# Two attention layers with expert networks: the first block's work spread into the second stage

### What is the reference?

```python
x = x + 0.5 * _L0_ffn_ref(_layernorm(x), ...)      # one 128x128 linear map, low-rank part folded in
x = x + _L0_attn_ref(_layernorm(x), ...)           # below
x = x + 0.5 * _L0_ffn_ref(_layernorm(x), ...)
x = x + 0.5 * _L1_ffn_ref(_layernorm(x), ...)      # 32 experts, top 8, and a shared one
x = x + _L1_attn_ref(_layernorm(x), ...)           # 16 heads, weights W + A B / 16
x = x + 0.5 * _L1_ffn_ref(_layernorm(x), ...)

def _L0_attn_ref(hidden, qkv_w, qkv_b, r_w1, r_b1, r_w2, r_b2):   # 16 heads of 8 channels
    q, k, v = heads(hidden @ qkv_w.T + qkv_b)
    scores = sigmoid(sigmoid(relu(hidden @ r_w1.T + r_b1) @ r_w2.T + r_b2))
    # per sequence and head, only the 102 (0.4 * 256) keys with the highest scores are kept
    keep = top_k(scores over keys, 102)
    w = softmax(where(keep, q k^T / sqrt(8), -1e30))
    return w v
```

### What was edited?

The two blocks become one: each engine runs its part of `front` and goes on with its part of the second stage, with added waits where the block's end stood for them. VectorE searches half 0 alone, all 13 rounds, at the end of `front`. Half 1's rounds are placed in the steps: three in step -2, three in step -1, two in each of the steps 0 to 2 and one in step 3. Its mask is turned and its places counted in step 4, in banks of its own. The weight split is cut up: ScalarE does its scalings and casts in six halves, one piece at each of the four score groups of steps -2 and -1 and at the end of the steps 0 to 5; GpSimd makes the low parts in twelve pieces, one per sequence of its loop. The folding of the low-rank parts moves into step -2.

```diff
-        keepT_ps = PS[:, 0, 0:SEQ]...
+        KEEP_BANKS = 1, 5
+        def keepT_ps(h): return PS[:, KEEP_BANKS[h], 0:P]...
+        def ranks_ps(h): return PS[:, KEEP_BANKS[h], SEQ:2 * SEQ]...
...
-                    for r in range(full + 1 + HALF_LAG):
-                        find(0, r), find(1, r - HALF_LAG)
-                        strike(0, r), strike(1, r - HALF_LAG)
+            def search(dve, h, first, last):
+                for r in range(first, last):
+                    find(dve, h, r)
+                    strike(dve, h, r)
+                search(dve, 0, 0, rounds)            # end of front, VectorE
...
-                    for i, (hi, w) in enumerate(zip(his, raws)):     # ScalarE, in front
-                        nc.scalar.mul(w, w, WS).then_inc(s_scaled, 1)
-                        act.wait_ge(s_scaled, i + 1)
-                        nc.scalar.copy(hi[:], w).then_inc(s_split, 1)
+            pieces = [(i, slice(u0, u1)) for i in range(3) for u0, u1 in ((0, 8), (8, UNITS))]
+            def split_high(act, k):
+                if k < 2 * len(pieces):
+                    i, part = pieces[k // 2]
+                    w = raws[i][:, part, :]
+                    ...
+                    if k % 2 == 0:
+                        nc.scalar.mul(w, w, WS).then_inc(s_scaled, 1)
+                    else:
+                        act.wait_ge(s_scaled, k // 2 + 1)
+                        nc.scalar.copy(his[i][:, part, :], w).then_inc(s_split, 1)
...
-                    for i, (hi, lo, w) in enumerate(zip(his, los, raws)):   # GpSimd, in front
-                        pool.wait_ge(s_split, 2 + i)
-                        nc.gpsimd.tensor_tensor(lo[:], w, hi[:], ALU.subtract)
+            def split_low(pool, k):
+                pool.wait_ge(s_split, k // 2 + 1)
+                if k < 2 * len(pieces):
+                    i, part = pieces[k // 2]
+                    part = slice(part.start, part.start + 4) if k % 2 == 0 else slice(part.start + 4, part.stop)
+                    nc.gpsimd.tensor_tensor(los[i][:, part, :], raws[i][:, part, :], his[i][:, part, :], ...
...
             def pe_step(pe, c):
+                if c == 0:
+                    pe.wait_ge(s_lora, 4)
+                    pe.wait_ge(s_places, 2)
                 ...
+                if c == 4:
+                    pe.wait_ge(s_ko, c)
+                    pe_keep(pe, 1)
+                    pe_ranks(pe, 1)
                 scores(1)
                 ...
+                if c == -2:
+                    pe_lora(pe)
...
                 def exps(b):                       # ScalarE
+                    if c < 0:
+                        split_high(act, 4 * (c + 2) + b)
...
                 if 0 <= a + 1 < BATCH:
                     act_xT(act, a + 1)
+                if 0 <= c < 6:
+                    split_high(act, 8 + c)
...
                 reduces(0)                         # VectorE
+                if c == -1:
+                    search_rest(dve, 3, 4)
+                if 0 <= c < 4:
+                    search_rest(dve, 6 + 2 * c, 7 + 2 * c)
...
+                if c == 4:
+                    dve_places(dve, 1)
                 reduces(1)
...
+                if c == -2:
+                    search_rest(dve, 0, 3)
+                    add_lora(dve)
+                if c == -1:
+                    search_rest(dve, 4, 5)
...
                 reduces(2)
+                if c == -1:
+                    search_rest(dve, 5, 6)
+                if 0 <= c < 3:
+                    search_rest(dve, 7 + 2 * c, 8 + 2 * c)
...
+                if c == 3:
+                    dve_keep(dve, 1)
...
                 for b in range(last):              # GpSimd
                     ...
+                    if b <= 12:
+                        split_low(pool, b)
...
-        front()
+        start, side_work = front()
         ...
         with nc.Block() as block:
             @block.tensor
             def _(pe):
+                start[0](pe)
                 kept[0](pe)
                 ...
```

More of the change, by code:

```diff
@@ L35 @@
 B_FFN, B_K, B_V, B_O = range(4)
-HALF_LAG = 4
 def head_of(v, j):
@@ L99, in program, with keepT_ps, ranks_ps @@
         keep = sb("keep", [P, 2, SEQ], F16)
-        keepT_ps = PS[:, 0, 0:SEQ].bitcast(F16).rearrange("p (t r) -> p t r", t=TPB)
+        KEEP_BANKS = 1, 5
+        def keepT_ps(h):
+            return PS[:, KEEP_BANKS[h], 0:P].bitcast(F16).rearrange("p (t r) -> p t r", t=TPB)
+        def ranks_ps(h):
+            return PS[:, KEEP_BANKS[h], SEQ:2 * SEQ].rearrange("p (t r) -> p t r", t=TPB)
         steps16 = sb("steps16", [P, KEEP], F16)
@@ L294, in program @@
         s_split_lo = sem("s_split_lo")
+        s_bd_lo = sem("s_bd_lo")
         s_wl = sem("s_wl")
@@ new lines, in front, with find, strike @@
+            full, rest = divmod(KEEP, 8)
+            def find(dve, h, r):
+                if r == 0:
+                    dve.wait_ge(s_z, h + 1)
+                wait(dve, s_taken[h], r)
+                nc.vector.max(top8[:, h, :], z[:, h, :]).then_inc(s_top[h], 1)
+                if r == full:
+                    dve.wait_ge(s_top[h], full + 1)
+                    nc.vector.memset(top8[:, h, rest:8], NEG).then_inc(s_top[h], 1)
+            def strike(dve, h, r):
+                dve.wait_ge(s_top[h], r + 1 if r < full else full + 2)
+                nc.vector.match_replace(z[:, h, :], top8[:, h, :], z[:, h, :], NEG).then_inc(s_taken[h], 1)
@@ new lines, in front, with front_sp, x_piece @@
+            rounds = full + 1
+            def search(dve, h, first, last):
+                for r in range(first, last):
+                    find(dve, h, r)
+                    strike(dve, h, r)
+            def front_sp(sp):
+                cuts = (0, 2 * TPB, 8 * TPB, TILES)
+                def x_piece(i):
+                    sp.dma_start(X[:, cuts[i]:cuts[i + 1], :], x_dram[:, cuts[i]:cuts[i + 1], :]).then_inc(s_x[i], 16)
+                x_piece(0)
+                for dst, src in early:
+                    sp.dma_start(dst[:], src).then_inc(s_load, 16)
+                sp.wait_ge(s_bias, 1)
+                for row in (0, LO_ROW):
+                    sp.dma_start(bias_raw[row:row + 1], io["biases"]).then_inc(s_bias_in, 16)
+                x_piece(1), x_piece(2)
+                sp.wait_ge(s_const, 1)
+                for dst, src in router_table:
+                    sp.dma_start(dst[:], src).then_inc(s_rload, 16)
+                for dst, src in late:
+                    sp.dma_start(dst[:], src).then_inc(s_late, 16)
+                for dst, name in zip(raws, ("wg", "wu", "wd")):
+                    sp.dma_start(dst, io[name]).then_inc(s_wl, 16)
+                for dst, name in ((wr_raw, "wr"), (m_bg, "bg"), (m_bu, "bu"), (m_bd, "bd"), (m_bds, "bds")):
+                    sp.dma_start(dst[:], io[name]).then_inc(s_wl, 16)
+                sp.dma_start(m_br[:], io["br"].partition_broadcast(P)).then_inc(s_wl, 16)
@@ new lines, in front_pool @@
+            def front_pool(pool):
+                nc.gpsimd.memset(minus_half[:], -0.5).then_inc(s_eps, 1)
+                nc.gpsimd.memset(epsilon[:], EPS).then_inc(s_eps, 1)
+                for s in (s_dT, s_dT_ps):
+                    pool.sem_inc(s, 1)
+                pool.wait_ge(s_eps, 2)
+                for t in range(BATCH + 4):
+                    if t < BATCH:
+                        rstds(pool, t * TPB, TPB, t, t % 2, s_first)
+                    if t >= 4:
+                        b = t - 4
+                        two = slice(b * TPB, (b + 1) * TPB)
+                        rstds(pool, b * TPB, TPB, b, 2 + b % 2)
+                        pool.wait_ge(s_rstd, b + 1)
+                        nc.gpsimd.tensor_tensor(shift[:, two], moments[:, two, 0], rstd[:, two],
+                                                ALU.mult).then_inc(s_product, 1)
+                        pool.wait_ge(s_product, b + 1)
+                        nc.gpsimd.tensor_scalar(shift[:, two], shift[:, two], -1.0, None, ALU.mult).then_inc(s_shift, 1)
+                nc.gpsimd.memset(kv_parts, 0.0).then_inc(s_vzero, 1)
+                nc.gpsimd.memset(vp[:], 0.0).then_inc(s_vzero, 1)
+                nc.gpsimd.memset(mz[:], 0.0).then_inc(s_vzero, 1)
+                nc.gpsimd.memset(w_tok[:, :, 3 * EXPERTS:4 * EXPERTS], 0.0).then_inc(s_vzero, 1)
+                pool.wait_ge(s_vzero, 2)
+                for w in range(2):
+                    ones = vp_pairs.rearrange("p i t g c -> p (i t g) c")[:, :, 24 * w + 2 * HD + w]
+                    nc.gpsimd.memset(ones, 1.0).then_inc(s_vzero, 1)
@@ new lines, in front_dve, with apply_step, read_rows, moments_of @@
+            def front_dve(dve):
+                nc.vector.memset(bias_raw, 0.0).then_inc(s_bias, 1)
+                nc.vector.memset(r_w2pad[:], 0.0).then_inc(s_const, 1)
+                nc.vector.memset(ones16[:], 1.0).then_inc(s_const, 1)
+                def apply_step(b, par, first_tile, ready, transposed, done):
```

(270 more changed lines are left out.)

236 lines of the change are left out of this document (5 added, 231 removed).

### What does the profiler show before the change?

One profiled execution on the slowest core, in us unless ns is written; L12 is line 12 of the kernel. 1 busy time (PEld: TensorE's weight loads), 2 busy tenths in 40 slices (PEclk: granted clock), 3 DMA queues, 4 the chain that ended last, 5 costly groups with the idle time before them and its releaser, 6 DMA issues.

```text
span 1110.5 us, 23908 instructions
## 1 busy us (share of the span) xinstructions
PE 1005.3 (91%) x8787; PEld 503.8 (45%) x8787; DVE 879.3 (79%) x1959; ACT 746.2 (67%) x1235; POOL 598.0 (54%) x754
## 2 busy tenths in 40 slices
PE   6938899998999999999988898988789999999997
PEld 4515455554444444444434444444434444444443
DVE  7767789885887788778878888988847887787875
ACT  3756777775556665666658888888756666666664
POOL 5851376865767766676550211232117566676664
PEclk9958999996999999999989999999969999999999
DMA  8000000003477336743600000000074467544770
GB/s 256 8 1 2 2 3 3 2 2 72 86 152 151 88 85 142 154 100 82 127 1 2 2 2 1 3 2 2 1 154 88 91 141 164 125 102 104 161 163 21
DMA packets 46403, 79.08 MB, mean 71 GB/s; under 512 B 4712, under 2 KB 11696, under 8 KB 45904
## 3 DMA queue, kind: packets, MB, share of 16 engines
q1 hardware_dynamic: 46288, 77.55, 31.6%
HBM read 74.40 MB, written 3.15 MB: 70 GB/s over the span
## 4 chain that ended last, share of the span: by engine, by line
PE 46%; DVE 18%; ACT 12%; POOL 8%; issue 8%; DVEq 0%; POOLq 0%; ACTq 0%
PE PS L2057 6%; PE PS L2058 6%; PE PS L2059 6%; ACT probs L1753 5%; POOL stacks L2232 4%; POOL xn L379 3%; PE PS L1548 3%; DVE probs L2179 3%; PE PS L2077 3%; DVE mz L1844 3%; PE PS L2079 3%; PE PS L2078 3%; DVE hid L2184 3%; PE PS L1517 2%; ACT PS L2145 2%
## 5 line engine op out<-in xcount | busy, mean ns | idle before, releaser
L2232 POOL TENSOR_TENSOR stacks<-hid,hid_hi 128x512 f16<-128x512 f32 x256 | 295.5, 1159 | 205.4 <-ACT hid_hi L2135 205.3
L2145 ACT ACTIVATE PS<-PS,m_bg 128x512 f32<-128x512 f32 x256 | 169.0, 660 | 161.1 <-PE PS L2059 160.7
L2179 DVE TENSOR_TENSOR probs<-PS,w_wide 128x512 f32<-128x512 f32 x256 | 175.8, 687 | 91.4 <-ACT PS L2145 90.6
L2184 DVE SCALAR_TENSOR_TENSOR hid<-PS,m_bu,probs 128x512 f32<-128x512 f32 x256 | 192.3, 751 | 9.0
L2135 ACT CAST hid_hi<-hid 128x512 f16<-128x512 f32 (+1 forms) x272 | 166.0, 610 | 32.8 <-DVE hid L2184 32.1
L1844 DVE TENSOR_REDUCE mz<-PS 128x2 f16<-128x512 f32 x256 | 165.1, 691 | 24.7 <-PE PS L1525 22.2
L1753 ACT ACTIVATE probs<-PS 128x1024 f32<-128x1024 f32 x128 | 131.7, 1029 | 32.9 <-PE PS L1517 32.7
L346 POOL TENSOR_TENSOR var_eps<-moments,epsilon 128x2 f32<-128x2 f32 (+1 forms) x88 | 17.5, 199 | 182.5 <-DVE moments L1873 169.2
L2057 PE MATMUL PS<-x_hi,wg_hi 128*128 128x512 f16 x272 | 103.9, 382 | 3.6 <-DVE probs L2179 3.6
L2058 PE MATMUL PS<-x_lo,wg_hi 128*128 128x512 f16 x272 | 103.8, 381 | 0.0
L2077 PE MATMUL PS<-hid_hi,wd_hi 128*128 128x512 f16 x256 | 97.2, 380 | 7.1 <-POOL stacks L2232 7.0
(11 more groups left out here) (238 smaller groups left out, 1961.0 us busy)
## 6 DMA issues: line engine op xcount, KB each, us to landing
w_wide<-w_scratch SPq DMA_DIRECT2D x128, 512.0 KB, 11.4
out_dram<-X SPq DMA_DIRECT2D x8, 256.0 KB, 16.8
w_wide<-wg_dram SPq DMA_DIRECT2D x1, 1088.0 KB, 7.6
w_wide<-wu_dram SPq DMA_DIRECT2D x1, 1088.0 KB, 9.9
w_wide<-wd_dram SPq DMA_DIRECT2D x1, 1088.0 KB, 10.0
w_scratch<-wT SPq DMA_DIRECT2D x16, 64.0 KB, 1.6
X<-x_dram SPq DMA_DIRECT2D x1, 768.0 KB, 5.2
sel<-sel_dram SPq DMA_DIRECT2D x1, 512.0 KB, 3.8
```

What stands on the lines that cost most here:

```text
L2145: nc.scalar.activation(gate_shared if k == 0 else gate, gate, ACT.Silu, bias=m_bg[0:m, e:e + 1], scale=1.0 / WS).then_inc(s_silu, 1)
L2179: nc.vector.tensor_tensor(gw[:, r, :], PS[:, (cp + k) % 2, :], w_wide[:, cp, k - 1, :], ALU.mult).then_inc(s_gw, 1)
L2184: nc.vector.scalar_tensor_tensor(hid[:, r, :], PS[:, 2 + (cp + k) % 2, :], m_bu[:, e:e + 1], gw[:, r, :], ALU.add, ALU.mult).then_inc(s_hi ...
L2232: nc.gpsimd.tensor_tensor(hid_lo(r), hid[:, r, :], hid_hi[:, r, :], ALU.subtract).then_inc(s_hlo, 1)
```

### How long did it take before?

| | us |
|---|---|
| median of three runs | 1112.88 |
| the profiled execution | 1112.32 |
| its span | 1110.5 |
| TensorE busy | 1005.3 (91%) |
| VectorE busy | 879.3 (79%) |
| ScalarE busy | 746.2 (67%) |
| GpSimd busy | 598.0 (54%) |

### What was expected?

TensorE does the kernel's work but idles 17.39 us before the second stage; 15.5 us gained there, less 5 for rounds, 1 for ScalarE's pieces and 2 for the mask, takes 1112.9 to about 1105.5 us, range 1100 to 1110.5.

### Faster or slower?

The edit saved 0.84% of the run time.

| | before | after |
|---|---|---|
| median, us | 1112.88 (1112.13 to 1113.79) | 1105.32 (1103.01 to 1105.64) |
| ratio to before | | 0.9916, 95% interval 0.9898 to 0.9935 |
| profiled execution, us | 1112.32 | 1105.16 |
| its span, us | 1110.5 | 1102.9 |
| TensorE busy, us | 1005.3 | 1009.0 |

The change makes the kernel 0.8% faster. The engines do the same work, in a few more instructions (23933 against 23908); nearly all that differs lies between 62 and 250 us of the span.

A forecast was written before the change was run, and what follows sets the result against it.

The forecast's parts named there:

- VectorE's search alone as what fills the gap: Before the second stage: in TensorE's 17.39 us of idle time VectorE searches, sitting 9.43 us waiting for half 1's scores.
- the idle stretch and the wait that takes half 0's search: Before the second stage: thirteen rounds of half 0 fit between 49 and 62 us, so it starts at 62.5, not 81.1.
- the head start: Second stage's start to first row maximum: about 13.5 us with three rounds, maximum at 76 us, 15.5 us gained.
- what the rounds give back: Later steps: ten more rounds, about 10 us of VectorE work, half counted as exposed, 5 us.
- the sum: Whole kernel: 15.5 - 5 - 1 - 2 = 7.5 us gained, for head start, rounds, ScalarE's pieces and mask.
- what ScalarE's pieces give back: In the steps: twelve half passes, 12 us in all, fall partly into waits; 1 us exposed.
- GpSimd's pieces: In the steps: GpSimd, busy 2.3 us of 10.7, has room for its pieces; nothing charged.
- the mask of half 1: Seventh step: turning it through TensorE, ScalarE, TensorE and VectorE in series costs 2 us.
- the number: Whole kernel: 1112.9 to about 1105.5 us; chance 0.85 of being faster by over 0.2%.
- The strongest way to slower: In the steps: all ten rounds and 12 us of ScalarE pieces lengthen them, 1119.4 us; chance of slower 0.07.

### Why was the prediction right?

In this part the steps are those of the pipeline, numbered from -2; a step's length runs from its first row maximum (VectorE's first reduction over the attention scores of a sequence) to that of the next step.

**The main cause.** The kernel is 7.6 us faster (1112.88 to 1105.32) because the second stage begins about 19 us earlier, at 62.1 instead of 81.1 us, and reaches its first row maximum 17.8 us earlier; the steps behind it then return about 10 us. It begins earlier because VectorE and ScalarE both had their long work taken from in front of that maximum. Each alone held it: with the ten later rounds of half 1's search put back in front of the first maximum the ratio to before was 0.9992, with ScalarE's scalings and casts put back ahead of the second stage's copies 0.9990, so either one undone takes the whole gain. The forecast spoke of VectorE's search alone as what fills the gap; ScalarE's passes filled it too. GpSimd's long work, whose end at 79.52 us was likewise in the gap before, was not put back alone. The barrier's removal has no measurable part in it: with the barrier alone put back the ratio was 0.9909 (0.9892 to 0.9926), against 0.9916 (0.9898 to 0.9935) for the whole change.

**Right: the idle stretch and the wait that takes half 0's search.** The forecast was that 13 rounds of half 0 alone fit between 49 and 62 us. They ran from 48.94 to 61.86 us.

**Right in kind, too small: the head start.** The forecast was a first row maximum at 76 us, 15.5 us earlier; it came at 73.70, 17.8 us earlier. The chain to it was taken over from before with three rounds added. But a wait of 1.68 us for TensorE in front of the maximum fell away, the places of one half took 0.77 us where those of both took 1.31, and TensorE ran this stretch at a mean granted clock of 0.75 instead of 0.50.

**Mis-sized: what the rounds give back.** The forecast was that 5 of 10 us of the ten rounds put into the steps would lengthen them. With these rounds left out, the way from the first maximum to the last step took 164.25 us, against 167.27: 3.0 us. They are not spread evenly. In the steps 1 and 2, two rounds each cost nothing measurable (11.49 us a step without them, 11.54 and 11.47 with them), since they end in VectorE's waits; with the rounds in and ScalarE's pieces out, these steps took 10.75 and 10.62 us, as long as before the change (10.66 and 10.65). In step -1 the rounds cost 1.3 us, because VectorE is then busy 9.35 of 9.45 us. In step 0 they went with 1.9 us more.

Those 1.9 us had no place in the sum: it says nothing of TensorE's clock, which was at half up to the first maximum before the change and at full in the steps -1 and 0. After it TensorE was busy 1.74 of 4.10 us in step -1 and was then granted 0.52 of full speed (the 1.2 GHz level) for 10.6 us, far into step 0. The Trainium skill, "TensorE: Matmul & The Clock Gate", Part 1, says that the throttled state is the default one and that activity releases it; the trace agrees, with 0.52 granted behind the thin stretch. The rounds were not what made the clock fall: with the ten rounds left out TensorE was busy 2.02 of 4.10 us there and fell to 0.50 too, but only for 3.4 us. What goes with the rounds is how long it stayed low. In the three kernels with rounds in step -1 (the kernel after, the one with the barrier back, the one with ScalarE's pieces out) step 0 had a mean clock of 0.79 to 0.82 and took 12.04 to 12.07 us; in the two without (all of half 1 in one piece, ten rounds left out) it had 1.00 and took 10.15 and 10.16 us. That the clock and not the rounds' own length makes up the 1.9 us is the reading of these traces; a kernel with the rounds and the full clock was not tried.

**Mis-sized: what ScalarE's pieces give back.** The forecast was 1 us, argued from a busy time of 8.2 in 10.7 us. The step that failed is that one: room in a busy share is not room at the place where the piece stands. It stands between a copy and the exponential of the next step, and TensorE waits for a copy that follows the exponential. With the pieces out of the steps, the steps 1 to 4 were shorter by 0.79, 0.85, 0.95 and 0.86 us, 3.45 us in all, and step 5, behind a smaller piece, by 0.40. Step -1 was 0.99 us longer in that kernel, so that its whole way to the last step was 2.9 us shorter. The Trainium skill, "TensorE: Matmul & The Clock Gate", in its opening table, gives ScalarE's queue as strictly first in, first out; the trace agrees, for an exponential whose scores were there at 105.95 us started at 106.81, right behind a cast that nobody was waiting for.

**Right: GpSimd's pieces.** The forecast was that they find room. In the kernel after, no other engine waited for GpSimd between 62 and 160 us.

**About the right size: the mask of half 1.** The forecast was 2 us. Step 4 grew by 2.22 us, of which 0.86 go with ScalarE's piece, so about 1.4 us are left to the turning of the mask; no run left it out.

So the number was met by luck, because errors offset: 17.8 us gained instead of 15.5, 9.7 given back instead of 8. The strongest way to slower, all rounds and all pieces at full length (22 us), did not come: rounds and pieces together returned about 6 to 7 us. What is left of the 9.7 us beside these and the mask, about 1.5 us or more, was not followed up; 0.78 us of it is step 0, which took 10.16 us without the rounds and 9.38 before the change.

### What carries over to other kernels?

In this kernel the barrier cost what the slowest engine still had to do in front of it (17.39 us of TensorE's time before, 0.97 after), so look at the last instruction of every engine: before the change ScalarE, GpSimd and VectorE ended within 6 us of each other, and with only VectorE's or only ScalarE's work moved the gain was nil. When work is put into a pipeline's steps, ask at each place which instruction of the same engine comes next and who waits for it: 2 us of VectorE work in front of waits was free in a step, 1 us of ScalarE work in front of an exponential cost 0.8 to 0.95. Such a step is read by its length in the trace, since effects of 1 to 3 us in 1100 are lost in the spread of the medians.

### What did the runs show that was not expected?

- TensorE's half clock came back in step -1 whether VectorE's rounds stood there or not (busy 1.74 of 4.10 us with them, 2.02 without), but it lasted about 10 us with them and 3.4 without, and step 0, partly under it, was 1.9 us longer.
- Two rounds of VectorE work in each of the steps 1 and 2 cost nothing, while one ScalarE pass of 1.07 to 1.19 us in a step cost 0.79 to 0.95, though ScalarE was busy only 9.02 of 11.54 us there.
- ScalarE's passes put back in front of the second stage took the whole gain, and yet the kernel was not slower than before (ratio 0.9990), though 1115 to 1117 us had been expected.
